# Neighbourhood attention after a Mamba layer: order of the softmax, the MLP and the first loads, and v stored by channel

**Profile.** One profiled execution on the slowest core, in us unless ns is written; L12 is line 12 of the kernel. 1 busy time (PEld: TensorE's weight loads), 2 busy tenths in 40 slices (PEclk: granted clock), 3 DMA queues, 4 the chain that ended last, 5 costly groups with the idle time before them and its releaser, 6 DMA issues. The chain is left out here.

```text
span 1269.3 us, 9544 instructions
## 1 busy us (share of the span) xinstructions
PE 1083.1 (85%) x3294; PEld 371.7 (29%) x3294; DVE 985.5 (78%) x695; ACT 545.8 (43%) x572; POOL 881.8 (69%) x349
## 2 busy tenths in 40 slices
PE   7789999799989989989878695899999699990567
PEld 2233333233323323323322231233333233330122
DVE  1399999899998999989999997000969695967683
ACT  5755866796747557566656240120120201010212
POOL 0079899897978697879897765000779794979770
PEclk8779999899999999989999998699999899995678
DMA  3144355434354435543544531846495649526002
GB/s 75 68 136 149 147 154 133 151 131 149 129 153 119 150 116 149 159 142 117 166 134 132 165 133 30 158 79 109 102 169 114 124 77 192 89 45 119 21 1 70
DMA packets 107639, 150.95 MB, mean 119 GB/s; under 512 B 75450, under 2 KB 76192, under 8 KB 106824
## 3 DMA queue, kind: packets, MB, share of 16 engines
q1 hardware_dynamic: 105992, 145.01, 44.2%
q10 hardware_dynamic: 1600, 5.34, 1.4%
HBM read 123.27 MB, written 10.70 MB: 106 GB/s over the span
## 5 line engine op out<-in xcount | busy, mean ns | idle before, releaser
L690 POOL TENSOR_TENSOR hc<-h,c_rep 128x1024 f32<-128x1024 f32 x192 | 451.3, 2359 | 178.2 <-DVE h L734 170.4
L734 DVE TENSOR_TENSOR_SCAN h<-a,bu 128x1024 f32<-128x1024 f32 x192 | 439.0, 2287 | 22.2 <-ACT a L564 4.6
L390 PE MATMUL y_ps<-hc,ident 128*128 128x512 f32 x768 | 381.5, 620 | 2.9 <-POOL hc L690 1.7
L564 ACT ACTIVATE a<-dt,a_neg 128x1024 f32<-128x1024 f32 x192 | 218.3, 1146 | 224.0 <-DVE h L734 218.5
L724 DVE TENSOR_TENSOR bu<-bu,u 128x1024 f32<-128x1024 f32 x192 | 232.1, 1209 | 16.9 <-PE bu L369 16.9
L1145 POOL TENSOR_TENSOR prod_p<-vw,at 128x3584 f32<-128x3584 f32 x18 | 130.8, 7264 | 153.8 <-DMA vw<-v_d 128.4
L390 PEld LDWEIGHTS y_ps<-hc,ident 128*128 128x128 f32 x768 | 144.0, 196 | 210.1 <-issue 187.4
L1028 PE MATMUL sc_ps<-x,w_up 128*64 128x512 f32 x672 | 179.7, 609 | 2.5 <-DMA x<-qk 2.5
L1028 PE MATMUL sc_ps<-x,w_low 96*64 96x512 f32 x672 | 178.1, 604 | 0.0
L369 PE MATMUL bu<-st,pick 96*64 96x512 bf16 (+1 forms) x512 | 118.5, 390 | 49.2 <-DVE h L734 45.1
L1166 DVE TENSOR_TENSOR acc_ps<-acc_ps,prod_v 128x512 f32<-128x512 f32 x156 | 109.1, 699 | 5.4
(11 more groups left out here) (122 smaller groups left out, 942.8 us busy)
## 6 DMA issues: line engine op xcount, KB each, us to landing
c_rep<-c_d SPq DMA_DIRECT2D x128, 512.0 KB, 3.7
c_rep<-c_d SPq DMA_DIRECT2D x128, 256.0 KB, 3.9
vw<-v_d SPq DMA_DIRECT2D x24, 532.0 KB, 9.2
x<-qk SPq DMA_DIRECT2D x72, 171.0 KB, 3.8
scores_d<-sc ACTq DMA_DIRECT2D x24, 196.0 KB
at<-scores_d SPq DMA_DIRECT2D x24, 196.0 KB, 5.1
x<-qk SPq DMA_DIRECT2D x24, 152.0 KB, 3.9
v_d<-v SPq DMA_DIRECT2D x24, 76.0 KB, 5.2
```

The lines of the kernel that those rows point to most:

```text
L390: mm = pe.matmul(y_ps[:, cols(th)], ident[:, :], hc[:, k % HC_RING, cols(th)], start=(n == 0 and d == 0), stop=(n == N_ST - 1))
L564: nc.scalar.activation(a[:, k % A_RING, :], dt[:, tile % 2, :], ACT.Exp, scale=a_neg[:, kind_of(tile), n:n + 1]).then_inc(exp_done, 1)
L690: nc.gpsimd.tensor_tensor(hc[:, k % HC_RING, :], h[:, k % H_RING, :], c_rep[:, k % C_RING, :], ALU.mult).then_inc(hc_done, 1)
L734: nc.vector.tensor_tensor_scan(scan_order(h[:, k % H_RING, :], d), scan_order(a[:, k % A_RING, :], d), scan_order(bu[:, k % 2, :], d), 0.0 ...
```

**Timings so far.**

| | before |
|---|---|
| median of 3 runs | 1270.98 us (1269.72 to 1272.98) |
| profiled execution, its own time | 1271.44 us |
| span of that execution in the trace | 1269.3 us, 9544 instructions |
| busy, share of the span | PE 85%, DVE 78%, POOL 69%, ACT 43% |
| mean granted TensorE clock | 0.923 of full speed |
| DMA | 150.95 MB, 119 GB/s on average |
| L1028, scores on PE | 10% of the chain that ended last (page) |
| L1145, product with v on GpSimd | 18 of 7264 ns; on VectorE 24 of 3877 ns |
| L1166, sums on VectorE | 156 of 699 ns |
| L958, load of `vw` | 24 loads of 532 KB, median 9.2 us to landing |

**Computes.**

```python
xn = batchnorm(x)                                     # mean and variance over all images and positions
qkv = _conv1x1(xn, qkv_w, qkv_b).reshape(Bx, 3, HEADS, HD, Hx, Wx)
q, k, v = (qkv[:, 0], qkv[:, 1], qkv[:, 2])
qk = jnp.concatenate([q * scale, k], axis=1)          # per head: 32 channels
attn = conv7x7(qk, dm_w) + dm_b + rel_bias            # 49 scores per head and position
attn = jax.nn.softmax(attn, axis=2)
patches = conv_general_dilated_patches(v, (7, 7))     # zero outside the image
out = jnp.einsum('bnckhw,bnkhw->bnchw', patches, attn).reshape(Bx, C, Hx, Wx)
x1 = x + _conv1x1(out, proj_w, proj_b)
return x1 + _conv1x1(gelu(_conv1x1(x1, c1_w, c1_b)), c2_w, c2_b)
```

**Change tried.** Six things are done together. The maximum and the subtraction for tile j+1 are issued on VectorE before it waits for GpSimd's part of tile j. VectorE's sums go by two products at a time into an accumulator of two parts, the first two products of a tile are written into it directly, and GpSimd's part is added by one more addition. The MLP's steps on VectorE move by one place in tiles 4 and 5, and ScalarE does image 0's GELUs before the last exp. v is stored in HBM as padded images by channel, in one transfer for each batch image, and its windows are read as 16 runs of 7 x 38 values for each image row; the separate zero borders go. Six of the eight batch-norm statistics move to the end of the Mamba part. The first q and k (heads 0 to 3) come before the other biases, images 1 and 3 of `x4` are issued by ScalarE, and on SP a tile's loads are issued before the next pair's `x4`.

```diff
+BN_VAR, BN_DONE = 3, 9
...
-DVE_MLP = {(4, 7): ((0, 0),), (5, 0): ((0, 8),), (5, 1): ((1, 0),), (5, 2): ((1, 8),), (5, 3): ((2, 0),), (5, 7): ((2, 8),)}
+DVE_MLP = {(4, WIN): ((0, 0),), (4, WIN + 1): ((0, 8),), (5, 1): ((1, 0),), (5, 2): ((1, 8),), (5, 3): ((2, 0),),
+           (5, WIN): ((2, 8),)}
...
                 times_b(k)
                 scan(k)
                 front(k)
+            for n in range(2 * B - 2):
+                left(dve, J("out", 4, n // 2, 1) if n // 2 == 2 else J("out", 4, 3, 1))
+                nc.vector.bn_stats(bn_stats[:, n, :], x1[:, n // 2, cols(n % 2)])
...
-        v = sb("v", [C, 2, H, HP])
-        zeros = sb("zeros", [IMAGES, R * V_ROW])
+        v = sb("v", [C, 2, HP, HP])
...
-        vw = sb("vw", [128, 2, WIN, HD, HP])
+        vw = sb("vw", [128, 2, HD, WIN, HP])
...
-        e_ps = ps("e_ps", [128, 3 * HALF])
-        acc_ps = ps("acc_ps", [128, HALF])
-        mx = e_ps[:, 3 * HALF - W:]
-        acc_v = acc_ps.rearrange("p (c x) -> p c x", x=W)
+        e_ps = ps("e_ps", [128, 2 * HALF])
+        acc_ps = ps("acc_ps", [128, 2 * HALF])
+        mx = e_ps[:, 2 * HALF - W:]
+        acc_v = acc_ps.rearrange("p (k c x) -> p k c x", k=2, x=W)
...
+        def put_image(eng, image):
+
+            b, hd = divmod(image, HEADS)
+            p = image // 2
+            left(eng, ("qkv", b, 2 * (hd // 4) + 1))
+            if p >= X4_RING // 2:
+                eng.wait_ge(scored, 2 * (p - X4_RING // 2) + 2)
+            for j in range(4):
+                rows = X4_ROWS if j < 3 else H
+                eng.dma_start(x4[32 * j:32 * j + 32, image % X4_RING, 0:rows, :],
+                              qk[32 * (hd % 4):32 * (hd % 4) + 32, hd // 4, b % 2, j:j + rows, :])\
+                    .then_inc(x4_in[p % (X4_RING // 2)], 16)
+
         def job_list():
...
+            seq = [("bias", 0), ("qkv", 0, 0), ("qkv", 0, 1), ("bias", 1), ("qkv", 0, 2), ("qkv", 0, 3), ("bias", 2),
+                   ("qkv", 0, 4), ("qkv", 0, 5)]
+            seq += [("qkv", b, i) for b in range(1, B) for i in range(6)]
...
-            sp.wait_ge(zeroed, 2)
-            for side in (0, R + H):
-                sp.dma_start(v_d[:, side:side + R].rearrange("i r c x -> i (r c x)"), zeros[:, :])\
-                    .then_inc(sides, 16)
-
             def put_x4(p):
 
...
                 for i in range(2):
...
+                    if i == 0 or p > 1:
+                        put_image(sp, 2 * p + i)
 
             def store_v(b):
                 left(sp, ("qkv", b, 5))
-                for hd in range(HEADS):
-                    sp.dma_start(v_d[HEADS * b + hd, R:R + H].rearrange("y c x -> c y x"),
-                                 v[HD * hd:HD * hd + HD, b % 2, :, :]).then_inc(v_stored[b], 16)
+                sp.dma_start(v_d[HEADS * b:HEADS * (b + 1)].rearrange("i c n -> (i c) n"),
+                             v[:, b % 2].rearrange("p y x -> p (y x)")).then_inc(v_stored[b], 16)
 
             def load_tile(j):
...
-                sp.wait_ge(sides, 32)
                 for b in range(4 * j // HEADS, (4 * j + 3) // HEADS + 1):
-                    sp.wait_ge(v_stored[b], 16 * HEADS)
+                    sp.wait_ge(v_stored[b], 16)
                 for i in range(4):
-                    src = v_d[4 * j + i]
-                    win = bass.AP(src.tensor, src.offset, [[V_ROW, H], [1, WIN * V_ROW]])
-                    sp.dma_start(vw[32 * i:32 * i + 32, j % 2].rearrange("p r c x -> p (r c x)"), win)\
+                    src = v_d[4 * j + i, 0]
+                    win = bass.AP(src.tensor, src.offset, [[HP, H], [HP * HP, HD], [1, WIN * HP]])
+                    sp.dma_start(vw[32 * i:32 * i + 32, j % 2].rearrange("p c r x -> p c (r x)"), win)\
                         .then_inc(vw_in[j % 2], 16)
...
 
             put_x4(0)
             put_x4(1)
+            put_x4(2)
             store_v(0)
-            put_x4(2)
             for p in range(PAIRS):
+                if p % 2:
+                    load_tile(p // 2)
                 if p + 3 < PAIRS:
                     put_x4(p + 3)
                 if p % 3 == 0 and p // 3 + 1 < B:
                     store_v(p // 3 + 1)
-                if p % 2:
-                    load_tile(p // 2)
                 if p % 2 == 0 and p >= 4:
                     store_o(p // 2 - 2)
                     if p // 2 - 2 == LAST_TILE[0]:
@@ -1006,6 +999,13 @@
 
...
+            for m in range(3):
+                bias(m)
+                for i in range(2):
+                    qkv(0, 2 * m + i)
...
-            act.wait_ge(left_dve, 3)
-            act.wait_ge(zeroed, 1)
-            for i in range(6):
-                qkv(0, i)
+            act.wait_ge(zeroed, 2)
+            for m in range(3):
+                act.wait_ge(left_dve, m + 1)
+                for i in range(2):
+                    qkv(0, 2 * m + i)
+                if m == 0:
+                    put_image(act, 1)
+            put_image(act, 3)
             for p in range(PAIRS):
                 store_scores(p)
                 if p % 3 == 0 and p // 3 + 1 < B:
                     for i in range(6):
                         qkv(p // 3 + 1, i)
-            exps(TILES - 1)
             for b in range(B):
+                if b == 1:
+                    exps(TILES - 1)
                 mlp(b)
...
-        def product(engine, j, dy, e, prod):
-
-            win = vw[:, j % 2, dy]
-            shifted = bass.AP(win.tensor, win.offset, [list(win.ap[0]), [1, WIN], [HP, HD], [1, W]])
-            return engine.tensor_tensor(prod[:, :, :, :], shifted,
-                                        e.unsqueeze(2).broadcast_to([128, WIN, HD, W]), ALU.mult)
+        def product(engine, j, dy, lo, hi, e, prod):
+
+            win = vw[:, j % 2, :, dy, :]
+            shifted = bass.AP(win.tensor, win.offset + lo, [list(win.ap[0]), [1, hi - lo], [WIN * HP, HD], [1, W]])
+            return engine.tensor_tensor(prod, shifted, e[:, lo:hi].unsqueeze(2).broadcast_to([128, hi - lo, HD, W]),
+                                        ALU.mult)
...
-        def sum_v(dve, base, first):
-
-            for n in range(1 if first else 0, WIN):
-                dve.wait_ge(pv, base + n - (1 if first else 0))
-                nc.vector.tensor_tensor(acc_v, prod_v[:, 0] if first and n == 1 else acc_v, prod_v[:, n],
-                                        ALU.add).then_inc(pv, 1)
...
-            for n in range(2 * B):
+            for n in range(2 * B - 2, 2 * B):
                 nc.vector.bn_stats(bn_stats[:, n, :], x1[:, n // 2, cols(n % 2)]).then_inc(bn_step, 1)
-            dve.wait_ge(bn_step, 2 * B)
+            dve.wait_ge(bn_step, 2)
...
+            def row(j, dy):
+                base = row_start(j, dy)
+                if base:
+                    dve.wait_ge(pv, base)
+                e = e_rows(dy, dy + 1)
+                if dy == 0:
+                    product(nc.vector, j, dy, 0, 2, e, acc_v).then_inc(pv, 1)
+                    product(nc.vector, j, dy, 2, WIN, e, prod_v[:, 2:]).then_inc(pv, 1)
+                    n = 2
+                else:
+                    product(nc.vector, j, dy, 0, WIN, e, prod_v[:, :, :, :]).then_inc(pv, 1)
+                    n = 1
+                for k in range(2 * n - 2, WIN - 1, 2):
+                    dve.wait_ge(pv, base + n)
+                    nc.vector.tensor_tensor(acc_v, acc_v, prod_v[:, k:k + 2], ALU.add).then_inc(pv, 1)
+                    n += 1
+                dve.wait_ge(pv, base + n)
+                nc.vector.tensor_tensor(acc_v[:, 0], acc_v[:, 0], prod_v[:, WIN - 1], ALU.add).then_inc(pv, 1)
+
             def tile(j):
                 dve.wait_ge(exped, j + 1)
                 nc.vector.tensor_reduce(den[:, 0, :], at[:, j % 2].rearrange("p k x -> p x k"), AX.X, ALU.add)\
...
                 for dy in range(DVE_ROWS[j]):
-                    base = row_start(j, dy)
                     for m, i in DVE_MLP.get((j, dy), ()):
                         mlp_out(m, i)
                         mlp_out(m, i + 1)
-                    if base:
-                        dve.wait_ge(pv, base)
...
-                    product(nc.vector, j, dy, e_rows(dy, dy + 1), prod_v).then_inc(pv, 1)
-                    sum_v(dve, base + 1, dy == 0)
-                base = pv_before(j + 1) - 1
-                dve.wait_ge(pv, base)
-                dve.wait_ge(pp, pp_before(j + 1))
-                nc.vector.tensor_tensor(acc_v, acc_v, acc_p[:, :, :], ALU.add).then_inc(pv, 1)
-                dve.wait_ge(pv, base + 1)
-                dve.wait_ge(soft, 3 * j + 3)
-                if j:
-                    dve.wait_ge(o_stored, 64 * j)
-                nc.vector.tensor_tensor(o_t[:, :, :], acc_v,
-                                        den[:, 1, :].unsqueeze(1).broadcast_to([128, HD, W]),
-                                        ALU.mult).then_inc(normed, 1)
-
-            maximum(0)
-            for j in range(TILES):
-                tile(j)
+                    row(j, dy)
```

(105 more changed lines are left out.)

**Effect.** The kernel now needs 3.4% less time.

The changed kernel takes 1226.07 us (1225.61 to 1229.27, 4 runs) beside 1270.35 us of the kernel before in the same comparison: a ratio of 0.9658, 95% interval 0.963 to 0.9686, so 3.4% faster. The profiled execution spans 1223.7 us (1269.3 before), at a mean granted TensorE clock of 0.940 (0.923).

The account below looks back on a forecast made before the run. The prediction took two chains, TensorE's scoring and GpSimd's tiles, to bound the attention. The last tile's start near 1149, plus 58 to the normalised tile and a 25.5 tail, gave about 1233 us, range 1218 to 1251.

Parts of the forecast that it names:

- Two chains: Attention: TensorE's scoring, then the last tile's scores and windows (24 us), and GpSimd's own chain both reach the last tile near 1149.
- The gap between tiles: GpSimd between tiles: the 7.7 us stand shrinks to say 3 us with the early maximum; five gaps give back some 23 us.
- ScalarE no longer holds up TensorE: TensorE's third q/k/v group: ScalarE no longer delays it; scoring then runs without stalls.
- Loads issued ahead of the next pair's copies: Issue order of loads: a tile's loads before the next pair's copies bring tiles to GpSimd several us earlier.
- Scoring starts 3 us earlier: TensorE's scoring in the attention: starts about 3 us earlier, near 806.5, and ends near 1124.5 without stalls.
- The last tile takes 58 us: Last tile's beginning to normalised tile: 58 us instead of 61.8; image 0's MLP wait out, sums shorter, image 2's MLP in.
- The tail of 25.5 us: From the normalised last tile to the kernel's end: 25.5 us after 1243.8 before, taken as unchanged.
- The strongest way to slower: Window loads in sixteen short runs per image row: 55 us instead of 12.5 a tile, kernel near 1285; slower 0.02.

**Why the prediction was right.**

The main cause of the gain is the place of the maximum in VectorE's order. Taken before VectorE waits for GpSimd's part of the tile, it fills idle time of 8.2 to 8.4 us in each of the first five tiles. Put back behind the normalisation in the changed kernel it made the time 1248.1 us instead of 1226.1, and as the only change to the kernel before it gave 1244.6 us instead of 1266.7: 22 us or 1.8% both ways, of 44 us or 3.4% in all. It pays on two chains. GpSimd no longer waits for exp (ahead of the fifth and sixth tile gaps of 7.7 and 9.0 us became 3.3 and 2.5), and ScalarE, which works in program order, no longer stands at the third tile's exp while the fourth image's q, k and v wait behind it; TensorE had lost 10.8 us there.

Point by point:

- *Two chains, TensorE's scores and GpSimd's tiles, share the attention; the last tile is reached by both at about 1149.* Right. It began at 1146.3; its exp was done at 1142.8 and the tile before it normalised at 1145.0. Counted from the beginning of the attention's block that is 364 us, where the prediction has 363. In the changed kernel's chain TensorE leads up to the tenth pair at 1071.3, then windows and GpSimd.
- *The gap between tiles shrinks to 3 us, and five gaps give back some 23.* The gap was right where it shrank (2.85, 3.25, 2.48 us), the five were not: ahead of the third and fourth tile GpSimd waits 8.9 and 8.5 us for windows, because TensorE's scores come no sooner. The sum did not rest on all five, as it took the later of the two chains.
- *ScalarE no longer holds up TensorE.* Right: the wait of 10.8 us is gone. Moving only the exp behind q, k and v in the kernel before took that wait away too, and gave 6.5 us (0.65%), less than the wait: the fourth tile then waited 7.75 us for its own maximum and exp.
- *Loads issued ahead of the next pair's copies bring tiles forward by several us.* Right for the tiles, small in the time: with the old order of issue the changed kernel took 1230.6 us, 0.5% more by the ratios, with intervals that overlap slightly, and its second to fourth tiles began 3.6 to 7.1 us later.
- *Scoring starts 3 us earlier, at 806.5, and ends at 1124.5.* It began at 804.1 and ended at 1120.5. Only 1.5 us of the start are the change's; the attention's block itself began 4.2 us earlier in this profiled execution, and in other executions with the new lines it began anywhere from 781.9 to 786.1. So part of the agreement in absolute times is luck.
- *The last tile takes 58 us instead of 61.8.* This is the term that was mis-sized: 51.1 us, 6.9 less. It is the largest part of what the sum was too high: 1233 was added up from times of the trace, and the traced span is 1223.7 us (the timed median, 1226.1, lies 2.4 us higher); the earlier start of the block is 4.2 us more, and 2.3 us go the other way with the tail and the tile's start within the block. The prediction gave one figure for three effects; the trace gives each. VectorE's waits within the tile fell from 14.1 to 8.1 us: the wait ahead of the first row (9.0 us and 1.7 between its two halves) is gone, and image 2's step ahead of the last addition put 4.1 us of waiting there, which made that addition 3.6 us late (GpSimd had ended at 1191.6, it began at 1195.2). VectorE's busy time fell from 46.7 to 42.4 us: the first row takes 7.2 us instead of 10.7, the other three 8.45 instead of 9.05 (a sum over 1024 elements takes 1.23 us, one over 512 elements 0.70). With the MLP's steps in their old places the changed kernel took 1231.3 us and its last tile 55.7 us.
- *The tail of 25.5 us stays.* It was 26.4.
- *The strongest way to slower: short runs make the windows late.* It did not come. A window transfer lands after 9.6 us (median) instead of 9.2, and the long stretch on the chain was 13.07 us instead of 12.54. The 55 us of that rival came from no row. The Trainium skill, "DMA: Bandwidth & Descriptors", section Specifications, wants transfers of at least 512 bytes for full rate. The runs are of 1064 bytes, and the small difference in landing agrees; no run here tests shorter ones.

The three changes of order alone (the maximum, the loads ahead of the copies, the MLP's places), in the kernel before, gave 1234.4 us. What v's storage, the sums by two, the batch-norm statistics and the earlier first q and k add together is the rest, 8 us or 0.7%. How it divides was not separated by runs; the traces put 2.4 us of it at the first scores and 3.1 us in the last tile, where the sums are.

**What to carry to other kernels.**

Where an engine waits for another's part of a sum, look for the first step of the next tile that is already possible, and issue it ahead of the wait: here a step of 4.7 us, moved into idle time of 8.4 us in each of five tiles, gave 22 us, as two other engines stood behind it. An engine that works in program order passes a wait on to all that stands behind it, so follow a long wait (TensorE for ScalarE) to the instruction at which the engine named was standing. With two chains of nearly equal length a saving on one pays only up to the other: 13.7 us on TensorE were worth 7 while GpSimd's gaps stayed.

**What the runs showed of the hardware.**

TensorE's wait cost more than its length. Granted clock in stretches before and after the wait (kernel before; columns: stretch, its length, busy time and instructions of PE, its weight loads, DVE, ACT and POOL, granted clock, DMA share, GB/s):

```profile
960.00:998.00 38.00, 38.00 (x175) 12.85 (x172) 30.60 (x30) 2.06 (x3) 37.06 (x13) 1.00 0.69 127
998.00:1010.00 12.00, 1.86 (x4) 0.55 (x4) 8.40 (x5) 3.21 (x4) 4.27 (x3) 0.70 0.03 8
1010.00:1018.00 8.00, 7.33 (x10) 1.78 (x12) 7.79 (x8) 3.66 (x5) 7.92 (x2) 0.50 0.81 186
```

After 38 us at 1.00 (2.4 GHz) and a wait of 10.8 us the next matmuls ran at 0.50 (1.2 GHz), and those of q, k and v took 7.33 us where they take 3.91 without the wait (timeline of TensorE, exp moved behind q/k/v):

```profile
1001.11 3.91 PE L1015 MATMUL g_ps<-x,qkv_s 96*64 96x512 f32 x8 [1.37 <-ACT qk L1091]
```

So the wait cost 10.8 us and some 3.4 more. The fall came with a much shorter wait too: with the early maximum as the only change to the kernel before, TensorE stood there for 1.72 us, the granted clock from 1001 to 1005 was 0.50, and the same matmuls took 6.23 us (timeline of TensorE):

```profile
998.81 6.23 PE L1015 MATMUL g_ps<-x,qkv_s 96*64 96x512 f32 x8 [1.72 <-ACT qk L1091]
```

The Trainium skill, "TensorE: Matmul & The Clock Gate", section What's actually happening, says that the slow clock is the default and activity releases it; the trace agrees (1.00 in the busy stretch, 0.50 behind the wait).

In the kernel before, VectorE's first sum of each tile has both operands in SBUF. It took 0.76 to 4.02 us, where the sums with one operand in PSUM took 0.70, and in all six tiles it ended 0.55 to 0.57 us after the GpSimd product that ran beside it. In the last tile (timelines of GpSimd and VectorE, kernel before), the product ends at 1203.85 and the sum at 1204.40:

```profile
1196.62 7.23 POOL L1145 TENSOR_TENSOR prod_p<-vw,at 128x3584 f32<-128x3584 f32 x1
1201.23 3.17 DVE L1166 TENSOR_TENSOR acc_ps<-prod_v 128x512 f32<-128x512 f32 x1
```

That this sum stood behind GpSimd's instruction is read from these times; no run changes it alone. The changed kernel writes the first two products straight into the accumulator in PSUM and has no such sum; in the last tile that is an estimated 2.5 us (3.17 - 0.70). In the other tiles VectorE waited for GpSimd anyway.

The copies of the next pair, issued behind a tile's windows instead of ahead of them, land after 6.4 us (median) instead of 3.8; with the old order put back in the changed kernel it is 3.8 again. They are needed two pairs later, and TensorE's scores show no wait for them. ScalarE waited for them once, for 0.8 us, before it wrote the fourth image's q.
